# The last inverse root on GpSimd, two tiles of the second half kept channel-first to the end, and the last norm tile by tile

## The chip, the cores and the metric

The kernel runs on one core of a Trainium2 chip. The metric is the device time of one execution in microseconds. Five engines work side by side and meet at semaphores: TensorE (PE; its weight loads PEld), VectorE (DVE), ScalarE (ACT), GpSimd (POOL) and SyncE (SP), which issues the loads of x and all stores.

## The reference

Everything is fp32; x is [16, 16, 16, 128] (image, height, width, channel). `_gn` is a group norm over 32 groups of 4 channels, without scale or shift. Cut to what matters:

```python
def _L0_conv_ref(x, gamma, beta, wq, bq, wk, bk, wv, bv, wo, bo):
    mean = jnp.mean(x, axis=(1, 2), keepdims=True); var = jnp.var(x, axis=(1, 2), keepdims=True)
    xn = (x - mean) * jax.lax.rsqrt(var + EPS) * gamma + beta
    q, k, v = (einsum('bhwc,cd->bhwd', xn, w) + b for w, b in ((wq, bq), (wk, bk), (wv, bv)))
    attn = softmax(einsum('bid,bjd->bij', qf, kf) * scale, axis=2)   # rows of one image attend to each other
    out = einsum('bij,bjd->bid', attn, vf).reshape(B, H, W, C)
    return x + einsum('bhwc,cd->bhwd', out, wo) + bo

x = x + _L0_conv_ref(_gn(x), ...)
x = x + jnp.tanh(jnp.einsum('btsd,do->btso', _gn(x), W) + b)
```

## The kernel before

The 16 images are two halves of 8. A half is 2048 positions by 128 channels, cut into K = 4 tiles of 512 columns (TW = 4 columns of the picture, 128 positions each). In the transposed layout channels stand on the partitions (`xT`, `x1T`, `x1hat`, `th`); in the natural layout positions do (`x_nat`, `y_nat`). Loads and stores need the natural layout, the norms and the attention the transposed one.

For each half: the tiles are transposed, normalised (`xhat`), projected, attended, and `add_attention` adds the attention's result (PSUM, `mix`) to `base` and gives `x1T`, the input of the second layer, while DVE takes its statistics. Then comes the second group norm: `channel_moments`, `group_means` on PE, `squared_deviations`, `group_variance` on PE, `variances` (`var`), the inverse root (`rstd`), `factors` (`shift`), and `normalise`, in which DVE, ACT and POOL each take some of the 8 images (`SHARES`) and write `x1hat` in two parts of two tiles each. The dense layer and tanh follow, and x1 is added.

The last stage differs by half. For the first half `dense_transposed` holds W1 still and streams a tile of 512 columns; the result is channel-first, so ACT's tanh adds the bias as a per-partition value; `add_tanh` adds `x1T`; `output_natural` transposes the sum; a copy (`evacuate("o")` on ACT for tiles 0 and 1, `output_copy` on DVE for 2 and 3) takes it to `y_nat`. For the second half `x1_natural` transposes x1 early; `dense_bias` writes the bias into a PSUM bank, `dense` adds four products of 128 columns with `x1hat` held still, so the result is natural at once; ACT takes tanh; `result` on DVE adds the transposed x1 and writes `y_nat`. The last tile goes through in two pieces of 256 columns. SP stores each tile when its copy is done, in a fixed order.

The inverse root has two forms. For the second norm of the first half POOL raises `var` to the power -0.5 (`inverse_root(0)`). For the second norm of the second half ACT takes a square root (`roots(1, 1)`) and DVE a reciprocal. ACT's root and tanh are in different function tables; a table load stands before and after that root:

```python
            evacuate("y", th, 0)
            act.preload_act_table(ACT.Sqrt)
            evacuate("o", y_nat, 0, O_ACT[:1])
            roots(1, 1)
            act.preload_act_table(ACT.Tanh)
            normalise(1, x1T, x1hat, 1)
```

The order on each engine is the order in which its program is written, by hand. PSUM has 8 banks: six in a ring, handed on by `LAST` and `LAST_BANK` in the last stage, and two of their own (`own`). A PE job that takes a bank waits until the job before it in that bank has been read.

Of the kernel before, what the change touches and what calls it, by code (L numbers as in the profile page):

```python
# [22 lines left out]
ALU = mybir.AluOpType  # L23
ACT = mybir.ActivationFunctionType
# [19 lines left out]
O_ACT = range(0, 2)  # L44
# [12 lines left out]
OWN_BANK = {("y", 1, 0): 0, ("y", 1, 1): 1}  # L57
# [3 lines left out]
LAST = [("y", 0, 0), ("y", 0, 1), ("y", 0, 2), ("y", 0, 3), ("x1", 1, 0), ("x1", 1, 1), ("x1", 1, 2), ("o", 0, 0),  # L61
        ("o", 0, 1), ("x1", 1, 3), ("o", 0, 2), ("o", 0, 3), ("y", 1, 2), ("y", 1, 3)]
LAST_BANK = [0, 1, 2, 3, 4, 5, 2, 0, 1, 3, 0, 1, 0, 1]
# [6 lines left out]
def build(nc, x, vectors, weights, bias, out):  # L70
# [4 lines left out]
    with ExitStack() as ctx:  # L75
# [90 lines left out]
        sum_done, o_dve_read = sem("sum_done"), sem("o_dve_read")  # L166
# [16 lines left out]

        def factor(n, h):

            return rstd[n][h][:, BH:2 * BH] if n == 0 else rstd[n][h][:, 0:BH]
# [10 lines left out]
        def bank_read(stage, h, k):  # L197

            if stage == "o":
                return (read["o"], k + 1) if k in O_ACT else (o_dve_read, k + 1 - len(O_ACT))  # L200
            return read[stage], (k + 1 if stage == "x1" else tile_no(h, k))

        def pieces(h, k):

            n = 2 if (h, k) == (HALVES - 1, K - 1) else 1
            return [slice(i * TN // n, (i + 1) * TN // n) for i in range(n)]

# [6 lines left out]
        def _(sp):  # L214
# [6 lines left out]
            for h, k in ((0, 0), (0, 1), (0, 2), (1, 0), (0, 3), (1, 1), (1, 2), (1, 3)):  # L221
                for i, piece in enumerate(pieces(h, k)):
                    sem_read, count = bank_read("o" if h == 0 else "x1", h, k)
                    sp.wait_ge(sem_read, count + i)
                    sp.dma_start(tile(out_n[h], k)[:, piece], tile(y_nat[h], k)[:, piece]).then_inc(out_done, 16)
                    stores += 1
            sp.wait_ge(out_done, 16 * stores)

        @block.gpsimd
        def _(pool):  # L230
# [70 lines left out]

            constants()
# [7 lines left out]
            for h in range(HALVES):  # L310
                normalise(1, x1T, x1hat, h)

        @block.scalar
        def _(act):
# [4 lines left out]
            def evacuate(stage, to, h, tiles=range(K)):  # L319
                for k in tiles:  # L320
# [3 lines left out]
                    elif stage == "y":  # L324
                        bias_of = vec[:, B1:B1 + 1] if h == 0 else 0.0
# [38 lines left out]

            def exponentials(h):
# [32 lines left out]
            normalise(1, x1T, x1hat, 0)  # L398
            evacuate("y", th, 0)
            act.preload_act_table(ACT.Sqrt)  # L400
            evacuate("o", y_nat, 0, O_ACT[:1])
            roots(1, 1)
            act.preload_act_table(ACT.Tanh)  # L403
            normalise(1, x1T, x1hat, 1)
            evacuate("o", y_nat, 0, O_ACT[1:])
            evacuate("y", th, 1)

        @block.tensor
        def _(pe):
# [57 lines left out]

            def queries(h):
# [37 lines left out]
            def x1_natural(h, k):  # L506
                pe.wait_ge(read["mix"], tile_no(h, k))
                transposes("x1", x1T, h, k)

            def dense_transposed(h, k):  # L510
                o = take_bank("y", h, k)
                wait_normalised(1, h, k)
# [286 lines left out]
```

## Time and profile before

| what | us |
|---|---|
| median of 3 runs (lowest to highest) | 66.48 (66.46 to 66.65) |
| the profiled execution | 66.75 |
| its span in the trace | 65.0 |
| last matmul of the kernel ends | 61.2 |
| the last store is issued | 62.52 |

The span runs from the first to the last instruction in the trace; 1.7 us of the execution lie around it. All times below count from the span's start. Comparisons of two kernels are made on the execution time; what happens inside is read from the span.

### The profile page before, as it was taken

To read this page: it belongs to the slowest core of one execution; us is meant where nothing else is said; L and a number is where in the kernel's file an instruction comes from. 1 tells how busy PE (TensorE), PEld (TensorE's weight loads), DVE (VectorE), ACT (ScalarE), POOL (GpSimd) and SP (SyncE) were. 2 spreads that over 40 slices of the span, in tenths; PEclk is the share of its full clock that TensorE was granted. 3 is DMA by queue.
4 is the path that set the end of the run, shared out by engine and by line. 5 is a ranking of instruction groups with operands and counts; after the bars stand their busy time and mean duration, and the time that the engine had idled before them with its cause. 6 is when DMAs were issued, how large, how long until landed. Compare 5 with 4: busy or idle time off the path is not lost.

```text
span 65.0 us, 1202 instructions
## 1 busy us (share of the span) xinstructions
PE 57.2 (88%) x375; PEld 44.7 (69%) x376; DVE 47.9 (74%) x200; ACT 36.9 (57%) x77; POOL 31.5 (48%) x57
## 2 busy tenths in 40 slices
PE   1999958699999999999999999999999999799600
PEld 0339646495548799899845999999943785687500
DVE  0038999689799679977999434645999999987440
ACT  0703737419988089976057300979548879982500
POOL 5870030109899899202998999794000006800000
PEclk9999999999999999999999999999999999999998
DMA  0589991000000000000000000000000004039962
GB/s 0 140 299 296 303 381 76 0 0 5 0 10 0 0 0 0 0 0 5 0 0 10 5 0 0 0 0 0 0 0 0 5 0 161 5 150 329 328 244 84
DMA packets 2749, 4.61 MB, mean 71 GB/s; under 512 B 435, under 2 KB 694, under 8 KB 2742
## 3 DMA queue, kind: packets, MB, share of 16 engines
q1 hardware_dynamic: 2592, 4.52, 20.4%
q8 instruction: 3, 0.05, 0.4%
q14 instruction: 4, 0.03, 0.1%
q10 hardware_dynamic: 150, 0.01, 0.1%
HBM read 2.43 MB, written 2.10 MB: 70 GB/s over the span
## 4 chain that ended last, share of the span: by engine, by line
PE 50%; DVE 27%; ACT 10%; DMA 5%; issue 2%; ACTq 1%; DVEq 1%
DVE stats L609 12%; PE ring L490 11%; PE own L479 9%; PE ring L503 8%; PE ring L472 5%; DMA b<-bias_dram 5%; PE ring L527 3%; DVE mv L615 3%; PE own L527 3%; DVE x1T L683 3%; ACT xhat L361 2%; PE ring L420 2%; ACT L403 2%; ACT xT L331 1%; PE own L454 1%
## 5 line engine op out<-in xcount | busy, mean ns | idle before, releaser
L298 POOL TENSOR_SCALAR x1hat<-x1T,rstd,shift 128x128 f32<-128x128 f32 x10 | 5.1, 527 | 9.9 <-DVE shift L646 9.9
L286 POOL TENSOR_SCALAR base<-xT,base_affine 128x256 f32<-128x256 f32 x16 | 8.6, 562 | 0.2
L479 PEld LDWEIGHTS own<-xhat,qT 128*128 128x128 f32 x64 | 7.8, 192 | 1.0 <-issue 1.0
L479 PE MATMUL own<-xhat,qT 128*128 128x128 f32 x64 | 8.4, 280 | 0.0
L490 PE MATMUL ring<-AM,xhat 128*128 128x128 f32 x64 | 7.9, 278 | 0.0
L503 PE MATMUL ring<-probsT,v_nat 128*128 128x128 f32 x64 | 7.6, 277 | 0.0
L490 PEld LDWEIGHTS ring<-AM,xhat 128*128 128x128 f32 x64 | 7.5, 193 | 0.0
L323 ACT ACTIVATE qT<-ring,u_kq 128x512 f32<-128x512 f32 x8 | 5.4, 692 | 3.5 <-PE ring L472 3.5
L472 PE MATMUL ring<-xhat,AM 128*128 128x512 f32 x16 | 7.3, 597 | 0.1
L503 PEld LDWEIGHTS ring<-probsT,v_nat 128*128 128x128 f32 x64 | 7.3, 192 | 0.0
L534 PE MATMUL ring<-idle 128*128 128x512 bf16 x16 | 6.1, 510 | 1.4 <-POOL idle L241 1.4
L683 DVE TENSOR_TENSOR x1T<-ring,base 128x512 f32<-128x512 f32 x8 | 5.3, 689 | 2.5 <-PE ring L503 2.2
L609 DVE BATCH_NORM_STATS2 stats<-xT 128x6 f32<-128x128 f32 x32 | 6.7, 274 | 0.4 <-ACT xT L331 0.4
L275 POOL TENSOR_TENSOR base<-xhat 128x1024 f32<-128x1024 f32 x2 | 4.7, 2360 | 4.3 <-ACT xhat L361 4.3
L609 DVE BATCH_NORM_STATS2 stats<-x1T 128x6 f32<-128x128 f32 x32 | 6.6, 279 | 0.1
L331 ACT COPY xT<-ring 128x512 f32<-128x512 f32 x8 | 4.5, 597 | 3.3 <-PE ring L420 3.0
L650 DVE TENSOR_SCALAR xhat<-xT,rstd,shift 128x128 f32<-128x128 f32 x18 | 5.8, 387 | 0.1
L420 PE MATMUL ring<-ident,x_nat 128*128 128x128 f32 x32 | 5.3, 313 | 0.1
L420 PEld LDWEIGHTS ring<-ident,x_nat 128*128 128x128 f32 x32 | 4.6, 169 | 1.0 <-issue 0.4
L472 PEld LDWEIGHTS ring<-xhat,AM 128*128 128x128 f32 x16 | 2.9, 190 | 3.4 <-issue 3.2
L331 ACT COPY v_nat<-ring 128x512 f32<-128x512 f32 x8 | 4.5, 581 | 1.2 <-PE ring L490 1.0
L534 PEld LDWEIGHTS ring<-idle 128*128 128x128 bf16 x17 | 2.1, 131 | 3.3 <-issue 1.7
(113 smaller groups left out, 100.9 us busy)
## 6 DMA issues: line engine op xcount, KB each, us to landing
x_nat<-x_dram SPq DMA_DIRECT2D x8, 256.0 KB, 5.6
out_dram<-y_nat SPq DMA_DIRECT2D x7, 256.0 KB, 2.8
w_sb<-weights_dram SPq DMA_DIRECT2D x1, 320.0 KB, 5.6
out_dram<-y_nat SPq DMA_DIRECT2D x2, 128.0 KB, 2.1
vec<-vectors_dram ACTq DMA_DIRECT2D x1, 3.5 KB, 3.8
b<-bias_dram ACTq DMA_DIRECT2D x1, 1.5 KB
```

The costliest lines, as they stand in the source:

```text
L286: last = pool.tensor_scalar(of_image(base[h], b), of_image(xT[h], b), base_affine[h][:, 0, b:b + 1], base_affine[h][:, 1, b:b + 1], ALU.mu ...
L323: ins = act.activation(tile(to[h], k), bank(stage, h, k)[:, :], ACT.Identity, bias=u_kq[:, 0:1])
L331: ins = act.copy(tile(to[h], k), bank(stage, h, k)[:, :])
L420: last = pe.transpose(col(out_t, i), col(src[h], TW * k + i), ident[:, :])
L472: pe.matmul(o[:, :], AM[:, 0:C], tile(xhat[h], k), start=True, stop=True).then_inc(made["q"], 1)
L479: pe.matmul(o, col(qT[h], w), col(xhat[h], w), start=(w == 0), stop=(w == W - 1))
L490: last = pe.matmul(col(o, i), col(xhat[h], TW * k + i), AM[:, C:2 * C], start=True, stop=True)
L503: last = pe.matmul(col(o, i), col(v_nat[h], TW * k + i), probsT[h][:, :], start=True, stop=True)
L534: pe.matmul(o[:, :], idle[:, 0:P], idle[:, :], start=True, stop=True)
L609: last = dve.bn_stats(stats[n][h][:, b, part, :], of_part(src[h], b, part))
L650: last = dve.tensor_scalar(of_part(to[h], b, part), of_part(src[h], b, part), factor(n, h)[:, b:b + 1], shift[n][h][:, b:b + 1], ALU.mult, ...
L683: last = dve.tensor_tensor(tile(x1T[h], k), bank("mix", h, k)[:, :], tile(base[h], k), ALU.add)
```

## The change

Five things change, all in the last third of the program.

- The second half's last inverse root is POOL's power too (`inverse_root(1)`); ACT's root, DVE's reciprocal and both table loads go.
- Tiles 0 and 1 of the second half take the first half's way: `dense_transposed`, tanh with the bias, `add_tanh`, `output_natural`, copy (`BACK`). Tiles 2 and 3 stay natural (`NATURAL`). The very last transposed tile is made in two banks (`o`, `o_rest`), copied half by ACT and half by DVE and stored in two pieces.
- The last norm is written in three steps, tile 0, tile 1, then tiles 2 and 3 (`of_step`, `last_normalise`), and PE waits by tile (`wait_last_normalised`). The shares of the images stay 4 on DVE, 2 on ACT, 2 on POOL.
- Tile 2 of the second half's `x1T` (`K_POOL`) is made by an ACT copy out of PSUM and a POOL add, no longer by DVE.
- Three of the six sums `add_tanh` run on POOL (`SUM_POOL`), three on DVE.

```diff
+BACK = [(0, 0), (0, 1), (0, 2), (0, 3), (1, 0), (1, 1)]
+NATURAL = [(1, 2), (1, 3)]
+SUM_POOL = [(0, 0), (0, 1), (1, 0)]
+SUM_DVE = [(0, 2), (0, 3), (1, 1)]
...
@@ sync
-            for h, k in ((0, 0), (0, 1), (0, 2), (1, 0), (0, 3), (1, 1), (1, 2), (1, 3)):
+            for h, k in BACK[:4] + NATURAL:
...
+            sp.wait_ge(*bank_read("o", 1, 0))
+            sp.dma_start(tile(out_n[1], 0), tile(y_nat[1], 0)).then_inc(out_done, 16)
+            for sem_read, count, piece in ((read["o"], len(O_ACT), HALF_TILE[0]), (o_dve_read, len(O_DVE), HALF_TILE[1])):
+                sp.wait_ge(sem_read, count)
+                sp.dma_start(tile(out_n[1], 1)[:, piece], tile(y_nat[1], 1)[:, piece]).then_inc(out_done, 16)
...
@@ gpsimd
+            def last_normalise(src, to):
+                pool.wait_ge(shift_done[1][1], 1)
+                for i, shares in enumerate(LAST_SHARES):
+                    for b in shares[2]:
+                        last = pool.tensor_scalar(of_step(to[1], b, i), of_step(src[1], b, i), factor(1, 1)[:, b:b + 1],
+                                                  shift[1][1][:, b:b + 1], ALU.mult, ALU.add)
+                    last.then_inc(norm_pool[1][1], 1)
...
-            for h in range(HALVES):
-                normalise(1, x1T, x1hat, h)
+            normalise(1, x1T, x1hat, 0)
+            pool.wait_ge(mix_copied, 1)
+            pool.tensor_tensor(tile(x1T[1], K_POOL), tile(x1T[1], K_POOL), tile(base[1], K_POOL), ALU.add).then_inc(pool_added, 1)
+            for h, k in SUM_POOL[:2]:
+                add_tanh(h, k)
+            inverse_root(1)
+            last_normalise(x1T, x1hat)
+            add_tanh(*SUM_POOL[2])
@@ scalar
             normalise(1, x1T, x1hat, 0)
+            act.wait_ge(made["mix"], tile_no(1, K_POOL))
+            act.copy(tile(x1T[1], K_POOL), bank("mix", 1, K_POOL)[:, :]).then_inc(mix_copied, 1)
             evacuate("y", th, 0)
-            act.preload_act_table(ACT.Sqrt)
-            evacuate("o", y_nat, 0, O_ACT[:1])
-            roots(1, 1)
-            act.preload_act_table(ACT.Tanh)
-            normalise(1, x1T, x1hat, 1)
-            evacuate("o", y_nat, 0, O_ACT[1:])
+            output_copy(0, 0)
+            output_copy(0, 1)
+            last_normalise(x1T, x1hat)
             evacuate("y", th, 1)
+            output_copy(1, 0)
+            output_copy(1, 1, HALF_TILE[0])
@@ tensor
-            x1_natural(1, 0)
-            x1_natural(1, 1)
+            x1_natural(1, 2)
             group_means(1, 1)
-            x1_natural(1, 2)
+            x1_natural(1, 3)
+            group_variance(1, 1)
             output_natural(0, 0)
-            group_variance(1, 1)
             output_natural(0, 1)
-            x1_natural(1, 3)
-            dense_bias(1, 0)
+            pe.wait_ge(var_done[1][1], 1)
+            dense_bias(1, 2)
             output_natural(0, 2)
-            pe.wait_ge(var_done[1][1], 1)
-            dense_bias(1, 1)
-            dense(1, 0)
-            dense(1, 1)
             output_natural(0, 3)
-            dense_bias(1, 2)
+            dense_transposed(1, 0)
+            dense_transposed(1, 1)
             dense(1, 2)
             dense_bias(1, 3)
             dense(1, 3)
+            output_natural(1, 0)
+            output_natural(1, 1)
@@ vector
+                    if (h, k) == (1, K_POOL):
+                        continue
...
+                        if h == 1 and k > K_POOL:
+                            dve.wait_ge(pool_added, 1)
...
             channel_moments(1, 1)
-            add_tanh(0, 0)
             squared_deviations(1, 1)
-            add_tanh(0, 1)
             variances(1, 1)
             add_tanh(0, 2)
+            add_tanh(0, 3)
             factors(1, 1)
-            normalise(1, x1T, x1hat, 1, range(0, 1))
-            add_tanh(0, 3)
-            normalise(1, x1T, x1hat, 1, range(1, PARTS))
+            last_normalise(x1T, x1hat)
             output_copy(0, 2)
-            result(1, 0)
             output_copy(0, 3)
-            result(1, 1)
+            add_tanh(1, 1)
             result(1, 2)
             result(1, 3)
+            rest_copy(1, 1, HALF_TILE[1])
```

On DVE, from the deviations of the last norm to the end of the program, before:

```order
L621 TENSOR_TENSOR spread<-mv,own 128x8
L622 COPY group_mv<-own 128x16
L623 TENSOR_TENSOR spread<-spread 128x8
L691 TENSOR_TENSOR th<-x1T,th 128x512
L628 SCALAR_TENSOR_TENSOR var<-own,group_mv 128x8
L691 TENSOR_TENSOR th<-x1T,th 128x512
L644 RECIPROCAL rstd<-rstd 128x8
L646 SCALAR_TENSOR_TENSOR shift<-group_mv,rstd 128x8
L650 TENSOR_SCALAR x1hat<-x1T,rstd,shift 128x8x16 x4
L691 TENSOR_TENSOR th<-x1T,th 128x512
L650 TENSOR_SCALAR x1hat<-x1T,rstd,shift 128x8x16 x4
L695 COPY y_nat<-ring 128x512
```

And the same stretch now:

```order
L702 TENSOR_TENSOR spread<-mv,own 128x8
L703 COPY group_mv<-own 128x16
L704 TENSOR_TENSOR spread<-spread 128x8
L709 SCALAR_TENSOR_TENSOR var<-own,group_mv 128x8
L782 TENSOR_TENSOR th<-x1T,th 128x512 x2
L725 SCALAR_TENSOR_TENSOR shift<-group_mv,rstd 128x8
L742 TENSOR_SCALAR x1hat<-x1T,rstd,shift 128x4x16 x8
L742 TENSOR_SCALAR x1hat<-x1T,rstd,shift 128x8x16 x4
L786 COPY y_nat<-ring 128x512 x2
L782 TENSOR_TENSOR th<-x1T,th 128x512
```

No sum stands ahead of `var` any more; two sums stand between `var` and `shift`, and the norm is twelve instructions in a row, eight of them half as long.

On POOL, from the end of the second half's residual to the end of the program, before and now:

```order
L279 TENSOR_TENSOR xsum<-base 128x128
L286 TENSOR_SCALAR base<-xT,base_affine 128x16x16 x8
L292 TENSOR_TENSOR rstd<-var,minus_half 128x8
L298 TENSOR_SCALAR x1hat<-x1T,rstd,shift 128x8x16 x10
L75 UNCONDITIONAL_BRANCH
```

```order
L322 TENSOR_TENSOR rstd<-var,minus_half 128x8
L328 TENSOR_SCALAR x1hat<-x1T,rstd,shift 128x8x16 x6
L354 TENSOR_TENSOR x1T<-x1T,base 128x512
L342 TENSOR_TENSOR th<-x1T,th 128x512 x2
L322 TENSOR_TENSOR rstd<-var,minus_half 128x8
L336 TENSOR_SCALAR x1hat<-x1T,rstd,shift 128x4x16 x4
L336 TENSOR_SCALAR x1hat<-x1T,rstd,shift 128x8x16 x2
L342 TENSOR_TENSOR th<-x1T,th 128x512
```

POOL did nothing between its share of the first half's norm and its share of the second's; now four instructions, the power last, stand there, and a sum follows.

On SP, the stores (with the semaphore that each waits for), before and now:

```order
L225 DMA out_dram<-y_nat 128x512 [waits o_read] x2
L225 DMA out_dram<-y_nat 128x512 [waits o_dve_read]
L225 DMA out_dram<-y_nat 128x512 [waits x1_read]
L225 DMA out_dram<-y_nat 128x512 [waits o_dve_read]
L225 DMA out_dram<-y_nat 128x512 [waits x1_read] x2
L225 DMA out_dram<-y_nat 128x256 [waits x1_read] x2
```

```order
L249 DMA out_dram<-y_nat0 128x512 [waits o_read] x2
L249 DMA out_dram<-y_nat0 128x512 [waits o_dve_read] x2
L249 DMA out_dram<-y_nat1 128x512 [waits x1_read]
L249 DMA out_dram<-y_nat1 128x256 [waits x1_read] x2
L252 DMA out_dram<-y_nat1 128x512 [waits o_read]
L255 DMA out_dram<-y_nat1 128x256 [waits o_read]
L255 DMA out_dram<-y_nat1 128x256 [waits o_dve_read]
```

The two pieces of tile 3 (`x1_read` x2) were the last to go; now three more stores, 512 KB, stand behind them.

## Rows read from the trace of the kernel before

**Rows 1.** The chain that ended last, its final stretch: start us, us, what.

```profile
50.79 0.72 DVE mv L615 x8
...
52.91 0.59 ACT y_nat L331
...
53.62 1.28 ACT L403
...
54.92 0.89 ACT x1hat L361 x2
...
55.90 2.02 PE own L527 x16
...
61.20 0.39 ACT th L327
...
61.69 0.42 DVE y_nat L701
```

**Rows 2.** PE's matmuls in order of time: start us, us, line, operation, out<-in, count.

```profile
46.97 3.60 PE L513 MATMUL ring<-x1hat,w_sb 128*128 128x512 f32 x8
...
58.60 1.16 PE L527 MATMUL ring<-w_sb,x1hat 128*128 128x128 f32 x8
...
60.01 1.16 PE L527 MATMUL ring<-w_sb,x1hat 128*128 128x128 f32 x8
```

**Rows 3.** DVE in order of time, where it makes the last two tiles of x1T.

```profile
47.79 1.29 DVE L683 TENSOR_TENSOR x1T<-ring,base 128x512 f32<-128x512 f32 x2
49.11 0.29 DVE L609 BATCH_NORM_STATS2 stats<-x1T 128x6 f32<-128x128 f32 x1
```

**Rows 4.** DVE in order of time, from the last variance to the norm.

```profile
53.03 0.17 DVE L628 SCALAR_TENSOR_TENSOR var<-own,group_mv 128x8 f32<-128x8 f32 x1
53.12 0.68 DVE L691 TENSOR_TENSOR th<-x1T,th 128x512 f32<-128x512 f32 x1
...
53.95 0.17 DVE L646 SCALAR_TENSOR_TENSOR shift<-group_mv,rstd 128x8 f32<-128x8 f32 x1
54.15 1.17 DVE L650 TENSOR_SCALAR x1hat<-x1T,rstd,shift 128x128 f32<-128x128 f32 x4
```

**Rows 5.** POOL in order of time: one add, the power, its last share of a norm.

```profile
32.89 1.27 POOL L278 TENSOR_TENSOR base<-base 128x512 f32<-128x512 f32 x1
...
39.88 1.67 POOL L292 TENSOR_TENSOR rstd<-var,minus_half 128x8 f32<-128x8 f32 x1
...
54.21 1.00 POOL L298 TENSOR_SCALAR x1hat<-x1T,rstd,shift 128x128 f32<-128x128 f32 x2 [9.62 <-DVE shift L646]
```

**Rows 6.** POOL and DVE side by side: order of time; two lines' durations, min/median/max ns.

```profile
19.42 2.08 POOL L278 TENSOR_TENSOR base<-base 128x512 f32<-128x512 f32 x2
...
55.20 0.96 POOL L298 TENSOR_SCALAR x1hat<-x1T,rstd,shift 128x128 f32<-128x128 f32 x1
...
55.24 0.68 DVE L691 TENSOR_TENSOR th<-x1T,th 128x512 f32<-128x512 f32 x1
...
L662 DVE SCALAR_TENSOR_TENSOR base_affine<-rstd,ones x2: 158/328/498, 20.2 to 28.4; 128x8 f32<-128x8 f32 x2
...
L676 DVE SCALAR_TENSOR_TENSOR probs<-probs,row,ones x2: 351/352/352, 26.9 to 41.3; 128x128 f32<-128x128 f32 x2
```

**Rows 7.** SP's DMA issues in order of time, and the stores' time from issue to landing.

```profile
3.11 1.97 SPq L219 DMA_DIRECT2D x_nat<-x_dram  x4
...
62.14 0.33 SPq L225 DMA_DIRECT2D out_dram<-y_nat  x1
...
62.52 0.43 SPq L225 DMA_DIRECT2D out_dram<-y_nat  x1
...
DMA to landing us min/median/max: 2.0/2.7/4.2
```

**Rows 8.** A stretch of 0.5 us: busy time of each engine, granted clock, DMA share, GB/s.

```profile
60.00:60.50 0.50, 0.50 (x5) 0.49 (x5) 0.00 (x1) 0.39 (x1) 0.00 (x0) 1.00 1.10 361
```

**Rows 9.** ACT in order of time: its last piece of the first half's norm.

```profile
45.91 0.49 ACT L361 ACTIVATE x1hat<-x1T,shift,rstd 128x128 f32<-128x128 f32 x1
```

More of the change, by code:

```diff
@@ L182, in of_part, with of_step @@
             return of_image(t, b)[:, part * WP:(part + 1) * WP, :]
+        def of_step(t, b, i):
+            first, last = ((0, TW), (TW, WP), (WP, W))[i]
+            return of_image(t, b)[:, first:last, :]
         def factor(n, h):
@@ L300, in normalise, with add_tanh @@
                     last.then_inc(norm_pool[n][h], 1)
+            def last_normalise(src, to):
[5 more added lines that the diff above has]
+                    last.then_inc(norm_pool[1][1], 1)
+            def add_tanh(h, k):
+                pool.wait_ge(read["y"], tile_no(h, k))
+                pool.tensor_tensor(tile(th[h], k), tile(x1T[h], k), tile(th[h], k), ALU.add).then_inc(sum_pool, 1)
             constants()
@@ L363, in normalise, with last_normalise, output_copy @@
                     last.then_inc(norm_act[n][h], 1)
+            def last_normalise(src, to):
+                act.wait_ge(shift_done[1][1], 1)
+                for i, shares in enumerate(LAST_SHARES):
+                    for b in shares[1]:
+                        last = act.activation(of_step(to[1], b, i), of_step(src[1], b, i), ACT.Identity,
+                                              bias=shift[1][1][:, b:b + 1], scale=factor(1, 1)[:, b:b + 1])
+                    last.then_inc(norm_act[1][1], 1)
+            def output_copy(h, k, piece=slice(0, TN)):
+                act.wait_ge(made["o"], BACK.index((h, k)) + 1)
+                act.copy(tile(y_nat[h], k)[:, piece], bank("o", h, k)[:, piece]).then_inc(read["o"], 1)
             def exponentials(h):
@@ L657, in normalise, with last_normalise @@
                     normalise_images(n, src, to, h, part, SHARES[n][h][0]).then_inc(norm_dve[n][h], 1)
+            def last_normalise(src, to):
+                dve.wait_ge(shift_done[1][1], 1)
+                for i, shares in enumerate(LAST_SHARES):
+                    for b in shares[0]:
+                        last = dve.tensor_scalar(of_step(to[1], b, i), of_step(src[1], b, i), factor(1, 1)[:, b:b + 1],
+                                                 shift[1][1][:, b:b + 1], ALU.mult, ALU.add)
+                    last.then_inc(norm_dve[1][1], 1)
             def base_factors(h):
@@ L690, in add_tanh, with rest_copy @@
                 dve.wait_ge(read["y"], tile_no(h, k))
[L691 removed]
+                dve.tensor_tensor(tile(th[h], k), tile(x1T[h], k), tile(th[h], k), ALU.add).then_inc(sum_dve, 1)
             def output_copy(h, k):
[L694 removed]
+                dve.wait_ge(made["o"], BACK.index((h, k)) + 1)
                 dve.tensor_copy(tile(y_nat[h], k), bank("o", h, k)[:, :]).then_inc(o_dve_read, 1)
+            def rest_copy(h, k, piece):
+                dve.wait_ge(made["o"], len(BACK) + 1)
+                dve.tensor_copy(tile(y_nat[h], k)[:, piece], bank("o_rest", h, k)[:, piece]).then_inc(o_dve_read, 1)
             def result(h, k):
[L698 removed]
+                dve.wait_ge(made["x1"], NATURAL.index((h, k)) + 1)
                 for i, piece in enumerate(pieces(h, k)):
```

70 lines of the change are left out of this document (49 added, 21 removed).

## The prediction, before the change was run

> **What bounds the kernel now.** I read the chain that ended last first, because it says which engine each stretch hangs on, and then each engine's rows in order of time at those places. The reader is to see in the chain [rows 1] that after DVE's moments (done at 51.51) the end hangs on ACT: a copy, the root, a table load of 1.28, then two pieces of the norm until 55.81. Only then does PE start the second half's dense tiles (55.90). From there PE sets the pace up to 61.2; tanh, the sum of the last piece and its store follow. I cut this stretch at four marks, with their times before: `var` starts at 53.03 and `shift` at 53.95 [rows 4]; PE starts the dense layer of tile 2 at 58.60 [rows 2]; the last store is issued at 62.52 [rows 7]. The span ends at 65.0. The change touches each interval between the marks, so the sum goes mark by mark.
>
> **Up to `var`: -0.70.** Before, DVE made tiles 2 and 3 of x1T in 1.29 and its statistics began at 49.11 [rows 3]. One add instead of two needs 0.68, as the DVE sum of that size in [rows 4], so they begin at 48.5: -0.61. The cover for the moved tile: ACT is free at 46.40 [rows 9], its copy out of PSUM takes 0.59 [rows 1], POOL's add of 512 columns 1.27 [rows 5], with 0.1 between them the tile is there at about 48.4. That is 0.1 before it is needed; if it is later, the statistics wait by as much. From 51.51 to `var` another 0.1 goes (bounds 0 and 0.2), as no sum stands ahead of it on DVE any more; the 1.5 between are mostly PE's two small products and their steps, which stay. `var` starts at 52.33.
>
> **From `var` to `shift`: +1.30.** Before this took 0.92 [rows 4], the root and the reciprocal included; the first table load lay earlier, beside other work. Now: `var` itself 0.17, 0.09 until POOL starts (as from 54.12 to 54.21 [rows 4, 5]), the power 1.67 [rows 5], 0.1 to DVE: 2.03. So the power is dearer than what it replaces, though 1.28 of table load go; that load hid behind nothing for ACT, but DVE and POOL were already at the norm during it.
>
> To this comes a wait. The DVE sum that stands behind `var` starts 0.09 after it [rows 4] and reads two SBUF tiles for some 0.68; POOL's power is issued in the middle of it, at 52.6. What two-input instructions do to each other shows in [rows 6]: `base_affine` of 8 columns took 158 ns alone and 498 ns when it started at 20.2, beside POOL's adds of 19.42 to 21.50; and POOL's piece of the norm at 55.20 took 0.96 instead of 0.50 when a DVE sum began 0.04 behind it. So the power can lose nothing, or the 0.5 that is left of the sum when it is issued. I take 0.2, near the middle: POOL's instructions seem to need the port only some time after their start, since the DVE sum at 55.24 got ahead of a POOL piece that had started first. `shift` starts at 54.56 and the interval is 2.23 long. `probs` speaks the other way: it reads two SBUF tiles too, started at 41.3 while the power (39.88 to 41.55 [rows 5]) was in its last 0.2, and took its usual 351 ns [rows 6]. The Trainium skill (SBUF — State Buffer, "Who interferes with whom") makes it a lock of the ports that VectorE and GpSimd share, held for the whole instruction, with VectorE taking part when both its inputs are in SBUF; `base_affine` agrees with that and `probs` does not. By that rule strictly, the sums and the power would go one after the other and the total below would be +1.2; by `probs` alone it would be +0.18.
>
> **From `shift` to the dense layer of tile 2: -1.60.** Before 4.65. Now tile 0 needs four half pieces on DVE and two on POOL. A whole piece takes 0.29 on DVE (1.17 for four [rows 4]) and 0.50 on POOL [rows 5]; a half piece lies between half of that and all of it. I take 0.21 and 0.40, nearer to the whole, since an 8-column instruction already lasts 0.17 [rows 4]. DVE starts 0.20 after `shift`, so tile 0 is ready at +1.1 and PE starts at +1.2 (before at +1.95). A transposed dense tile takes PE 0.9 (3.60 for four [rows 2]). Two make 3.0. Tiles 2 and 3 are normalised at 0.20 + 0.84 + 0.84 + 1.17 = 3.05. PE starts tile 2 at +3.05. Bounds: with half pieces at half price PE alone sets 2.7, at full price DVE 3.7. The product of tiles 0 and 1 on PE is no dearer than before, but their 0.44 each of transposes back move behind tile 3, off this interval.
>
> **From there to the last store's issue: +1.28.** Before 3.92. Up to the second piece of tile 3 nothing changes: same products 1.41 apart [rows 2], same two tanh pieces, same two sums. Before, that piece's store was the last. Now SP has three more to issue behind it. Issues in a row cost 0.33 (a store alone), 0.38 (62.14 to 62.52) or 0.49 (four loads in 1.97) [rows 7]; I take 0.43: 1.28 for three, last issue at +5.2. Their data are no later: PE's eight transposes end near +3.45, ACT copies tile 0 after its tanh pieces (+3.75) and the half of tile 1 by +4.0, DVE its half by +4.2 behind its two sums. Bounds +1.0 and +1.5. POOL's sum for tile 0 (1.27, from about +0.1) and DVE's for tile 1 are done long before PE asks.
>
> **Landing: +0.10.** A store needs 2.0 alone and 2.7 for 256 KB [rows 7]. Four tiles, 1 MB, now go from +2.6 on; at the 361 GB/s of [rows 8] they take 2.9, so the last byte cannot leave much before +6.2, close to what the issue allows. I take 0.1, bounds 0 and 0.4.
>
> **The sum.** -0.70 + 1.30 - 1.60 + 1.28 + 0.10 = +0.38. The span goes from 65.0 to 65.4, the profiled execution from 66.75 to 67.13. That execution lies 0.27 above the median of the runs, so against the median I expect 66.48 + 0.38 = 66.86, rounded to 66.85. About 0.3%, 0.2 us here, is what a measurement of this kernel can tell from no change.
>
> **The rivals.**
>
> *The power is quicker than its row (faster).* The 1.67 is one record of one instruction. Its only reader, DVE's `shift`, stood behind `probs` in DVE's program, which ran from 41.3 for 0.35 [rows 6], past the recorded end of 41.55; so the trace does not show when the result was usable. The bound from below is POOL's 0.50 for any small piece [rows 5]. Halfway, 1.1, and no wait for the port: 0.38 - 0.57 - 0.2 = -0.39, 66.1. It decides from a power of 1.3 downwards. The Trainium skill (Perfetto Trace Analysis, "GPSIMD Engine Instruction") calls a GpSimd span in a profile unreliable and wants spacing of starts instead. No row here has that spacing for the power. Against: the recorded end of a POOL add is where a held DVE instruction went on, 19.42 and 1.27 [rows 5] against 20.2 and 0.498 [rows 6].
>
> *No wait and quick issues (no change).* The power slips past the sum, and stores in a row are issued 0.38 apart: 0.38 - 0.2 - 0.15 = +0.03, 66.5. For it: `probs` beside the power. Against: the piece at 55.20.
>
> *The sums and the power in turn (slower by much).* If the power holds the port throughout, or comes behind both sums, `shift` follows two sums and the power: 52.33 + 0.09 + 1.29 + 1.67 = 55.4, 0.84 later than in my sum: +1.2, 67.7. For it: `base_affine`, held to the end of POOL's add. Against: `probs`.
>
> **How the numbers follow.** Main course 0.42, with a range of its own of 66.6 to 67.1; quick power 0.22; no wait and quick issues 0.22; in turn 0.14. The range goes from 66.05 to 67.6: it leaves out about 0.1 below, of the quick power, and 0.08 above. Faster: 0.22 and 0.04 of the no-wait case, 0.26. Same: 0.18 of that case and 0.07 of the main course, 0.25. Slower: 0.35 and 0.14, 0.49.
>
> **What the changed profile would show.** `var` at 52.3, no idle DVE between its add and the statistics. Then the power's start at 52.6 and its length, and `shift` at 54.5: an end before 54.0 makes the first rival right, after 55 the last. PE's first transposed dense tile of the second half 1.2 after `shift`, tile 2 at 3.05. Five stores issued in a row at the end, some 0.43 apart, with their copies done before. I would be wrong if half pieces cost POOL as much as whole ones and beside DVE more, if the wait for POOL's add of tile 2 holds up the statistics, or if the last stores wait for copies and not for SP.

## The result: slower by 1.7 us, beyond the range

| kernel | median us (lowest to highest, runs) |
|---|---|
| before | 66.56 (66.46 to 67.67, 4) |
| changed | 68.34 (68.18 to 69.30, 4) |

The ratio of the changed kernel's time to that of the kernel before is 1.026, interval 1.0227 to 1.0293: slower by 1.5 to 1.95 us. The forecast was 66.85, its range ended at 67.6. The likeliest direction came, the size did not.

Some executions of these kernels take 1.5% and more longer at a lower granted clock; ratios and intervals are taken from the others alone, so they need not be those of the medians (in e1 and e2 below only one such run was left, hence no ratio), and the profiled execution of the changed kernel is one of the long ones, 69.3 us with a span of 67.6 where the others have spans near 66.6. So start times are not compared with those of before; I count from a mark that both have, the start of PE's dense layer of the first half, 46.97 before [rows 2] and 48.21 now. Everything behind this mark repeats to about 0.02 in a second profile of the changed kernel (e5 below), up to the landing of the last store.

The changed kernel in order of time, from the mark on (start us, us, engine, line, operation, out<-in, count, and in brackets the idle time before and what ended it):

```profile
48.19 1.27 POOL L354 TENSOR_TENSOR x1T<-x1T,base 128x512 f32<-128x512 f32 x1 [2.34 <-ACT x1T L460]
48.21 3.60 PE L586 MATMUL ring<-x1hat,w_sb 128*128 128x512 f32 x8
...
49.03 0.69 DVE L772 TENSOR_TENSOR x1T<-ring,base 128x512 f32<-128x512 f32 x1
...
49.76 1.64 DVE L690 BATCH_NORM_STATS2 stats<-x1T 128x6 f32<-128x128 f32 x8
...
51.44 0.71 DVE L696 BATCH_NORM_AGGREGATE mv<-stats 128x2 f32<-128x12 f32 x8
...
53.56 0.17 DVE L709 SCALAR_TENSOR_TENSOR var<-own,group_mv 128x8 f32<-128x8 f32 x1 [0.48 <-PE own L520]
53.65 1.29 DVE L782 TENSOR_TENSOR th<-x1T,th 128x512 f32<-128x512 f32 x2
53.81 2.03 POOL L322 TENSOR_TENSOR rstd<-var,minus_half 128x8 f32<-128x8 f32 x1 [1.27 <-DVE var L709]
...
55.87 0.17 DVE L725 SCALAR_TENSOR_TENSOR shift<-group_mv,rstd 128x8 f32<-128x8 f32 x1 [0.94 <-POOL rstd L322]
...
56.08 2.94 DVE L742 TENSOR_SCALAR x1hat<-x1T,rstd,shift 128x64 f32<-128x64 f32 x12
56.15 2.77 POOL L336 TENSOR_SCALAR x1hat<-x1T,rstd,shift 128x64 f32<-128x64 f32 x6 [0.31 <-DVE shift L725]
...
57.18 1.10 PE L586 MATMUL ring<-x1hat,w_sb 128*128 128x512 f32 x2 [1.39 <-DVE x1hat L742]
...
59.07 1.16 PE L610 MATMUL own<-w_sb,x1hat 128*128 128x128 f32 x8
```

These rows answer to [rows 1 to 5]. `var` comes 5.35 after the mark (before 6.06), `shift` 2.31 after `var` (before 0.92), the dense layer of tile 2 3.20 after `shift` (before 4.65). The chain that ended last now runs through POOL where ACT's root and table load stood in [rows 1]:

```profile
53.56 0.18 DVE var L709
...
53.81 2.04 POOL rstd L322
...
55.87 0.18 DVE shift L725
```

The end of SP's program, against [rows 7], in order of time; the last line is the time from issue to landing of the last two stores (min/median/max us):

```profile
61.69 0.33 SPq L249 DMA_DIRECT2D out_dram<-y_nat  x1
...
62.61 0.33 SPq L249 DMA_DIRECT2D out_dram<-y_nat  x1
...
62.99 0.44 SPq L249 DMA_DIRECT2D out_dram<-y_nat  x1
63.48 0.45 SPq L252 DMA_DIRECT2D out_dram<-y_nat  x1
63.97 0.94 SPq L255 DMA_DIRECT2D out_dram<-y_nat  x2
...
DMA to landing us min/median/max: 2.7/2.8/2.8
```

The second piece of tile 3 is issued at 62.99, 3.92 after PE's start on tile 2, as before. Three issues stand behind it, 0.49 apart; the last, at 64.46, is 1.47 later than where the kernel before was done issuing, and its bytes need 2.73 to land where they needed 2.12 (this number, and those of landing in the table below, come from the last semaphore event of the stores). In stretches of 0.5 us, against [rows 8] (behind the engines: granted clock, DMA share, GB/s):

```profile
60.50:61.00 0.50, 0.50 (x5) 0.50 (x5) 0.44 (x2) 0.36 (x1) 0.00 (x0) 1.00 1.06 385
...
62.00:62.50 0.50, 0.50 (x5) 0.27 (x3) 0.34 (x1) 0.50 (x3) 0.00 (x0) 1.00 0.09 25
62.50:63.00 0.50, 0.01 (x1) 0.00 (x0) 0.50 (x3) 0.50 (x2) 0.00 (x0) 1.00 0.94 365
63.00:63.50 0.50, 0.00 (x0) 0.00 (x0) 0.25 (x1) 0.08 (x1) 0.00 (x0) 1.00 0.56 197
63.50:64.00 0.50, 0.00 (x0) 0.00 (x0) 0.00 (x0) 0.00 (x0) 0.00 (x0) 1.00 0.80 260
64.00:64.50 0.50, 0.00 (x0) 0.00 (x0) 0.00 (x0) 0.00 (x0) 0.00 (x0) 1.00 0.82 277
64.50:65.00 0.50, 0.00 (x0) 0.00 (x0) 0.00 (x0) 0.00 (x0) 0.00 (x0) 1.00 1.03 385
...
65.50:66.00 0.50, 0.00 (x0) 0.00 (x0) 0.00 (x0) 0.00 (x0) 0.00 (x0) 0.56 0.93 283
```

From 60.5 to 62.0 the DMA engines move the last two tiles of the first half, stand nearly empty until 62.5 and then move about 1 MB by 66.05: half of the whole output leaves in the last 3.5 us, behind the last matmul (62.5). They are not full all that time: from 63.0 to 64.5 the share is 0.56 to 0.82, with a pause between one piece and the next, so up to there the issues set the pace; only from 64.5 on do the engines have work without a gap. All engines but SP have been idle since 63.24.

### The profile page after: what moved, and what is told of

It reads as the page before. It is cut to its first block, busy times and chain, and to the rows that moved or that the text cites. A ratio compares the mean times of both kernels' runs of the same rounds, so it can differ in the third digit from the quotient of the medians.

```text
span 67.6 us, 1184 instructions
## 1 busy us (share of the span) xinstructions
PE 57.0 (84%) x361; PEld 43.5 (64%) x362; DVE 46.4 (69%) x200; ACT 36.3 (54%) x79; POOL 38.9 (58%) x64
## 4 chain that ended last, share of the span: by engine, by line
PE 59%; DVE 10%; DMA 9%; ACT 5%; POOL 4%; SPq 2%; issue 2%; DVEq 1%; POOLq 0%
PE ring L557 11%; PE ring L570 11%; DMA w_sb<-weights_dram 9%; PE own L546 8%; PE ring L586 7%; PE ring L539 5%; PE ring L481 3%; POOL rstd L322 3%; SPq L240 2%; DVE stats L690 2%; ACT xhat L409 2%; PE ring L617 2%; PE own L520 2%; PE ring L610 2%; PE own L610 2%
## 5 line engine op out<-in xcount | busy, mean ns | idle before, releaser
L772 DVE TENSOR_TENSOR x1T<-ring,base 128x512 f32<-128x512 f32 x7 | 4.7, 690 | 2.5 <-PE ring L570 2.2
L481 PEld LDWEIGHTS ring<-ident,x_nat 128*128 128x128 f32 x32 | 4.1, 161 | 2.8 <-DMA x_nat<-x_dram 2.5
L586 PE MATMUL ring<-x1hat,w_sb 128*128 128x512 f32 x10 | 4.7, 600 | 1.4 <-DVE x1hat L742 1.4
```

Of the source, the lines that this page charges most:

```text
L481: last = pe.transpose(col(out_t, i), col(src[h], TW * k + i), ident[:, :])
L586: pe.matmul(o[:, :], w_sb[:, W1], tile(x1hat[h], k), start=True, stop=True).then_inc(made["y"], 1)
```

## The experiments

The theory to be tested (A): the time goes in the last third, by the power, which is longer than the root it replaces and waits besides behind a DVE sum, and by the stores, which all come at the end. Its main rival (B): the change disturbs the beginning of the program, where the profile of the changed kernel was late. Inside A a rival for the end of the program (A2): not SP's issues but the bytes set the landing. Every kernel below computes the whole reference.

All runs in one table, each as the profile shows it, intervals in us: from the mark to `var`, on to `shift`, on to the dense layer of tile 2, on to the last store's issue, on to its landing, and from the mark to the end of the span.

| kernel | to `var` | `shift` | tile 2 | last issue | landed | mark to end |
|---|---|---|---|---|---|---|
| before | 6.06 | 0.92 | 4.65 | 3.92 | 2.12 | 18.06 |
| changed | 5.35 | 2.31 | 3.20 | 5.39 | 2.73 | 19.37 |
| e5, changed again | 5.37 | 2.31 | 3.20 | 5.37 | 2.61 | 19.24 |
| e1, power alone | 6.07 | 2.30 | 4.16 | 3.91 | 3.11 | 19.94 |
| e2, sums ahead of `var` | 5.99 | 1.93 | 3.17 | 5.37 | 2.69 | 19.53 |
| e3, other order at the end | 5.35 | 2.30 | 3.20 | 7.35 | 2.45 | 21.05 |
| e4, two stores from ACT | 5.36 | 2.31 | 3.18 | 4.41 | 3.88 | 19.54 |
| e10, one store less | 5.36 | 2.31 | 3.19 | 4.89 | 3.14 | 19.28 |
| e6, root, two tiles transposed | 5.36 | 1.51 | 4.07 | 5.35 | 2.68 | 19.36 |
| e7, power, all natural | 5.57 | 2.31 | 3.56 | 3.91 | 2.45 | 18.20 |
| e11, e7 again | 5.57 | 2.31 | 3.56 | 3.92 | 2.69 | 18.43 |
| e8, root, all natural | 5.58 | 1.51 | 4.44 | 3.91 | 2.25 | 18.08 |
| e9, e8 with one sum and one transpose moved | 5.36 | 0.91 | 5.05 | 3.91 | 2.12 | 17.74 |

The runs were made on three chips (e1 to e4, e5 to e8, e9 to e11), where the kernel before itself scattered more: 66.67 to 68.97, 66.90 to 70.84 and 66.45 to 72.02 us. So the ratios there have wide intervals, and kernels run together are also set against one another.

### e1: the power alone

In the kernel before, only the root is replaced:

```diff
-            act.preload_act_table(ACT.Sqrt)
             evacuate("o", y_nat, 0, O_ACT[:1])
-            roots(1, 1)
-            act.preload_act_table(ACT.Tanh)
@@ gpsimd
+            inverse_root(1)
@@ vector, factors
-                    if h == HALVES - 1:
-                        step(dve.reciprocal(r[:, 0:BH], r[:, 0:BH]))
```

> The kernel before, with one part of the change alone: the last inverse root by POOL's power, without ACT's root, the table loads and DVE's reciprocal. Theory A (the power is dearer than what it replaces, and waits for the DVE sum that runs beside it): the power is recorded with about 2.0 us, shift starts near 55.4 instead of 53.95, ACT joins the norm at once, PE starts the second half's dense layer near 56.8 instead of 55.9, and the time is 67.4, 0.9 above before. Theory B (the power costs nothing net, since the table load it removes held ACT back as long; the loss of the whole change lies elsewhere): 66.5, no change.

Measured: 70.56 us median (68.94 to 72.18, 4 runs, without a ratio; the kernel before 66.67 to 68.97).

```profile
53.34 0.17 DVE L626 SCALAR_TENSOR_TENSOR var<-own,group_mv 128x8 f32<-128x8 f32 x1
...
53.43 0.68 DVE L687 TENSOR_TENSOR th<-x1T,th 128x512 f32<-128x512 f32 x1
53.59 2.02 POOL L292 TENSOR_TENSOR rstd<-var,minus_half 128x8 f32<-128x8 f32 x1 [8.69 <-DVE var L626]
...
55.64 0.17 DVE L642 SCALAR_TENSOR_TENSOR shift<-group_mv,rstd 128x8 f32<-128x8 f32 x1 [1.53 <-POOL rstd L292]
```

`shift` comes 2.30 after `var`, 1.39 later than before; 0.49 of this is won back, since ACT no longer loads a table when the norm starts, so tile 2 is 0.90 late: the power costs 0.9 on the path, by itself. That it costs nothing is refuted. The mark to the end grew by more, 1.88, because the landing took 3.11 instead of 2.12. That second part was not foreseen. The copies of the first half's last tiles now stand behind the norm, so their stores come closer to the last ones; that this made the landing longer is not shown, as it is one profile and landings scatter by themselves (e7 and e11 below).

### e2: the two sums ahead of `var`

```diff
-            variances(1, 1)
             add_tanh(0, 2)
             add_tanh(0, 3)
+            variances(1, 1)
```

> The changed kernel with DVE's two sums that stood between var and shift put ahead of var, so that nothing of DVE reads two SBUF tiles while POOL takes the power. Theory A (the power of 2.03 was 1.67 and a wait of 0.36 for DVE's first sum): the record of the power falls back to 1.67; var starts 0.8 later, shift 0.45 later than in the changed kernel, time 68.65. Rival (a power whose start was not queued simply takes 2.0): the record stays at 2.0, shift 0.8 later, time 69.0.

Measured: 70.71 us median (68.23 to 72.80, 4 runs, without a ratio). What it was for is in the power's own record. The line L322 (min/median/max ns of its two instructions, one for each half), first here, then in the changed kernel:

```profile
L322 POOL TENSOR_TENSOR rstd<-var,minus_half x2: 1652/1656/1661, 41.3 to 54.9; 128x8 f32<-128x8 f32 x2
```

```profile
L322 POOL TENSOR_TENSOR rstd<-var,minus_half x2: 1659/1845/2031, 41.1 to 53.8; 128x8 f32<-128x8 f32 x2
```

With no DVE sum beside it the power takes 1.65, with one 2.03: the 0.37 go with the sum, as the expectation said of a wait. Moving the sums gains nothing, since `var` then comes 0.64 later and `shift` 0.26 later.

### e3: another order at the end

Tiles 0 and 1 are transposed back, copied and stored ahead of tile 3 (PE shown; ACT, DVE and SP follow the same order):

```diff
             dense(1, 2)
+            output_natural(1, 0)
+            output_natural(1, 1)
             dense_bias(1, 3)
             dense(1, 3)
-            output_natural(1, 0)
-            output_natural(1, 1)
```

> The changed kernel with another order at the end: tiles 0 and 1 of the second half are transposed back, copied and stored before the dense layer of tile 3, whose two pieces are again the last stores. Theory A (the tail costs three more issues in a row on SP and a full DMA queue behind them): last issue near 5.1 after PE starts tile 2 instead of 5.4, landing 2.1 after the issue instead of 2.75, time 67.3, 0.9 below the changed kernel. Rival (the loss lies in the beginning of the kernel, where the changed kernel's runs show a lower granted clock, and the tail is only moved): 68.1.

Measured: 69.42 us (68.56 to 69.74, 4 runs), ratio 1.0272, interval 1.0126 to 1.0418. It did not help. PE, and one issue of SP, in order of time:

```profile
57.84 1.16 PE L613 MATMUL own<-w_sb,x1hat 128*128 128x128 f32 x8
...
59.16 0.66 PE L484 MATMUL ring<-ident,th 128*128 128x128 f32 x4 [0.17 <-POOL th L344]
...
60.32 0.44 PE L602 MATMUL ring<-ident,th 128*128 128x128 f32 x2 [0.17 <-DVE y_nat L789]
...
61.00 1.16 PE L613 MATMUL ring<-w_sb,x1hat 128*128 128x128 f32 x8
61.14 2.53 SPq L249 DMA_DIRECT2D out_dram<-y_nat  x1
```

Tile 3 starts 3.16 after tile 2 where it starts 1.41 after it in the changed kernel (59.07, 60.48): its place in PE's program is now behind POOL's sum for tile 0 and behind a copy that frees a bank. And one store's issue occupied SP for 2.53, so that the next ones came late. While it lasted, a transfer of 16 KB was under way on the queue that the profile calls instruction (q8), from 61.35 to 63.30, and the issue ended 0.37 behind it; the last section comes back to this. So this run says little of the order by itself.

### e4: two of the last stores from ACT's queue

```diff
-            sp.wait_ge(*bank_read("o", 1, 0))
-            sp.dma_start(tile(out_n[1], 0), tile(y_nat[1], 0)).then_inc(out_done, 16)
@@ scalar
             output_copy(1, 1, HALF_TILE[0])
...
+            act.dma_start(tile(out_n[1], 0), tile(y_nat[1], 0)).then_inc(out_done, 16)
...
+            act.dma_start(tile(out_n[1], 1)[:, HALF_TILE[0]], tile(y_nat[1], 1)[:, HALF_TILE[0]]).then_inc(out_done, 16)
```

> The changed kernel with two of the last three stores (tile 0 and ACT's half of tile 1) issued by ACT from its own queue, beside SP. Theory A1 (SP's issues in a row, 0.49 each, set the end): the last issue comes 0.9 earlier and the time falls by as much, 67.3. Rival A2 (the DMA engines are full then, and the 1 MB of the last four tiles sets the end): the issues come earlier but the landings hardly do, 67.9. Rival B (the beginning): 68.1.

Measured: 68.19 us (67.91 to 70.62, 4 runs), ratio 1.0157, interval 1.0072 to 1.0242. The last issues of ACT and SP in order of time:

```profile
61.60 0.46 ACTq L469 DMA_DIRECT2D out_dram<-y_nat  x1
...
61.84 0.45 SPq L253 DMA_DIRECT2D out_dram<-y_nat  x1
```

and its stretches of 0.5 us (last two numbers: DMA share, GB/s):

```profile
61.00:61.50 0.50, 0.00 (x0) 0.00 (x0) 0.50 (x2) 0.42 (x2) 0.00 (x0) 1.00 1.16 311
61.50:62.00 0.50, 0.00 (x0) 0.00 (x0) 0.09 (x1) 0.00 (x0) 0.00 (x0) 1.00 0.98 193
62.00:62.50 0.50, 0.00 (x0) 0.00 (x0) 0.00 (x0) 0.00 (x0) 0.00 (x0) 1.00 1.11 221
```

The last issue came 0.98 earlier, the landing none: 4.41 and 3.88 make 8.29, the changed kernel's 5.39 and 2.73 make 8.12. The DMA engines' share stays at 0.98 or more in every stretch from 60.5 to 64.0. That is what the rival A2 expected, but the test is not a clean one. In this profile SP's issue of the first half's last store took 1.17 instead of 0.33, so part of that store was still under way when the last four tiles came: from 2.9 after PE's start on tile 2 to the end the engines moved 1.29 MB, in the changed kernel 1.08. And at a share near 1 they moved only 193 to 221 GB/s between 61.5 and 62.5. So it is shown that earlier issues did not bring an earlier landing here, not that the 1 MB alone holds the end. The Trainium skill (DMA: Bandwidth & Descriptors, "Issuing engines are not separate DMA queues") says that DMAs of different issuing engines run on the same 16 DMA engines and that a second issuer saves only issue time; this run agrees, with 0.98 saved at the issue and nothing at the landing.

### e10: the last transposed tile in one store

ACT copies all of tile 1, and one store of 256 KB takes the place of two of 128 KB:

```diff
-            output_copy(1, 1, HALF_TILE[0])
+            output_copy(1, 1)
@@ vector
-            rest_copy(1, 1, HALF_TILE[1])
```

> The changed kernel with the last transposed tile in one bank, one copy on ACT and one store of 256 KB instead of two banks, two copies and two stores. If pieces of 128 KB cost the end (one issue more, and rows of 1 KB for which the DMA engines move less): last issue 0.5 earlier, last landing 0.3 earlier, 0.3 below the changed kernel. If only the 1 MB counts: same.

Measured: 68.14 us (67.57 to 72.86, 12 runs), ratio 1.017, interval 1.0108 to 1.0232. The last issue and its time to landing:

```profile
62.32 0.46 SPq L255 DMA_DIRECT2D out_dram<-y_nat  x1
...
DMA to landing us min/median/max: 3.1/3.1/3.1
```

One issue less: the last is 0.50 earlier, and its landing takes 0.41 longer. From tile 2's start to the landing it is 8.03, against 8.12 and 7.98 in the two profiles of the changed kernel. That is what was expected if only the 1 MB counts. But this profile has the same delay as e4: the issue of the first half's last store took 1.10, and 1.26 MB moved in the end instead of 1.08. So the number of pieces is not cleared either; what stays is that one issue less bought nothing.

### e5 and e6: the changed kernel again, and with ACT's root

e5 is the changed kernel unaltered, on another chip. e6 gives it back the root with its table loads; as ACT is then busy with a load, DVE takes 5 and POOL 3 of the 8 images of tiles 0 and 1:

```diff
-LAST_SHARES = [(range(0, 4), range(4, 6), range(6, BH)), (range(0, 4), range(4, 6), range(6, BH)),
+LAST_SHARES = [(range(0, 5), (), range(5, BH)), (range(0, 5), (), range(5, BH)),
@@ scalar
+            act.preload_act_table(ACT.Sqrt)
+            roots(1, 1)
             output_copy(0, 0)
             output_copy(0, 1)
+            act.preload_act_table(ACT.Tanh)
```

> The changed kernel once more, as the one to compare the next three with, for a profile without the late start of its first one. By theory A (all of the loss lies behind the first attention of the second half) its marks, counted from PE's start on the second half's attention product, are those of the first profile: var +9.0, shift +11.3, dense layer of tile 2 +14.5, last issue +19.9, last landing +22.6, against +9.7, +10.7, +15.3, +19.2, +21.3 before; time 1.4 to 1.7 above before. By theory B (a lower granted clock at the beginning, with this program and not with that before) PE's start itself lies later than 43.3 in a profile that is not disturbed.

> The changed kernel with the inverse root back on ACT and DVE, both table loads included; ACT has no share in the norm of tiles 0 and 1 (DVE takes 5 images, POOL 3), so that the second load has time. Theory A (the power costs 1.4 on the path): shift comes 0.8 after var instead of 2.3, tile 2 of the dense layer starts 1.2 earlier than in the changed kernel, and since the tail hangs on that start the time falls by 1.2. Rival (the end is set by the bytes to be stored, so an earlier start only waits longer there): 0.4 or less below the changed kernel.

Measured: e5 68.60 us (68.18 to 70.04, 6 runs), ratio 1.0172, interval 1.009 to 1.0253; e6 68.30 us (67.72 to 71.04, 12 runs), ratio 1.0116, interval 1.0063 to 1.0169. e5 repeats the intervals of the first profile. In e6 `shift` comes 0.80 earlier, but tile 2 no earlier (1.51 and 4.07 make 5.58, against 5.51). PE in order of time:

```profile
55.17 1.10 PE L590 MATMUL ring<-x1hat,w_sb 128*128 128x512 f32 x2 [0.96 <-POOL x1hat L336]
...
56.56 1.10 PE L590 MATMUL own<-x1hat,w_sb 128*128 128x512 f32 x2 [0.29 <-POOL x1hat L336]
```

Both transposed tiles wait for POOL's three images. What the root wins, the missing ACT share gives back: without the power, the norm by tile has one engine less.

### e7 and e11: the changed kernel with all tiles natural

The power, the norm by tile and the moved sums stay; tiles 0 and 1 go the way of the kernel before:

```diff
-BACK = [(0, 0), (0, 1), (0, 2), (0, 3), (1, 0), (1, 1)]
-NATURAL = [(1, 2), (1, 3)]
+BACK = [(0, 0), (0, 1), (0, 2), (0, 3)]
+NATURAL = [(1, 0), (1, 1), (1, 2), (1, 3)]
@@ tensor
-            dense_transposed(1, 0)
-            dense_transposed(1, 1)
+            dense(1, 0)
+            dense(1, 1)
...
-            output_natural(1, 0)
-            output_natural(1, 1)
```

> The changed kernel (with the power) with tiles 0 and 1 of the second half dense in the natural layout as before; tile 2 by ACT and POOL, the sums on POOL and the norm by tile stay. Theory A (the transposed tiles' three stores behind the last piece cost 1.5 of issues and 0.65 of landing): last issue 3.9 after PE starts tile 2 instead of 5.4, landing 2.1 to 2.4 later; time 1.8 to 2.1 below the changed kernel, 0.3 below before. Rival (the stores crowd together in either layout): 1 below the changed kernel at most.

> The kernel of e7 once more (natural tiles, the power), beside e9 on one chip. Its marks are those of e7: shift +11.55, tile 2 +15.1, last landing +21.4 to 21.5; its time within 0.3 of before. If theory A holds for e9, it is 0.6 above e9.

Measured: e7 66.79 us (66.34 to 71.52, 6 runs), ratio 0.9871, interval 0.9788 to 0.9955; e11, on another chip, 67.12 us (66.56 to 71.44, 12 runs), ratio 0.9966, interval 0.9919 to 1.0013. Against the transposed kernels of the same calls, the lowest runs are 1.84 apart (e5 68.18) and 1.01 apart (e10 67.57).

```profile
54.82 0.17 DVE L718 SCALAR_TENSOR_TENSOR shift<-group_mv,rstd 128x8 f32<-128x8 f32 x1 [0.93 <-POOL rstd L315]
...
56.08 2.05 PE L601 MATMUL own<-w_sb,x1hat 128*128 128x128 f32 x16 [0.43 <-DVE x1hat L735]
```

Tile 2 starts only 0.6 later from the mark (11.44 against 10.86), since natural tiles also start as soon as their share of the norm is done; the stores then leave one by one, and from tile 2 to the landing it is 6.37 and 6.61 instead of 8.0 to 8.1. Nearly the whole loss of the change goes with the transposed way of two tiles. The power, which alone put tile 2 0.90 late in e1, is paid for here by the moved sums, the tile made by ACT and POOL and the norm by tile: tile 2 starts 11.44 after the mark, before 11.63.

### e8 and e9: natural tiles and ACT's root

e8 is e7 with the root as in e6. e9 is e8 with one of DVE's two sums moved behind the first step of the norm, and one of PE's x1 transposes moved behind the group means:

```diff
             add_tanh(0, 2)
-            add_tanh(0, 3)
             factors(1, 1)
-            last_normalise(x1T, x1hat)
+            last_normalise(x1T, x1hat, range(0, 1))
+            add_tanh(0, 3)
+            last_normalise(x1T, x1hat, range(1, 3))
@@ tensor
             x1_natural(1, 0)
-            x1_natural(1, 1)
             group_means(1, 1)
+            x1_natural(1, 1)
```

> Both: ACT's root with its table loads, and tiles 0 and 1 natural; tile 2 by ACT and POOL, the sums on POOL and the norm by tile stay from the change. If the two costs add (theory A): shift at 53.2 on the scale of the trace of before (53.95 there), tile 2 of the dense layer at 57.0 to 57.4 (58.6), last issue 61, and the time is 1.2 to 1.5 below before: 65.1. Rival (PSUM banks: tile 2's bank waits for ACT's copy of the first half's tile 2, which stands behind the second table load and ACT's piece of the norm): 0.5 below before.

> The kernel of e8 (ACT's root, natural tiles) with DVE's reciprocal and shift taken out from behind two sums: one sum stands ahead of them, the other behind the norm of tile 0; and one transposed x1 tile instead of two ahead of the group means on PE. Theory A (in e8 the reciprocal waited 0.87 for the two sums, and var came 0.2 late): var at +9.0 from PE's start on the second half's attention product (9.25 in e8), shift at +10.1 (10.76), tile 2 of the dense layer at +14.4 to 14.6 (15.20), last landing at +20.7 (21.36), time 0.6 below e8 and 0.7 below before. Rival (ACT's second table load and its piece of the norm, or POOL's three images a tile, hold PE up in any case): tile 2 at +15.0, 0.2 below e8.

Measured: e8 67.02 us (66.38 to 69.53, 12 runs), ratio 0.9945, interval 0.9896 to 0.9994; e9 66.75 us (66.11 to 66.91, 6 runs), ratio 0.9878, interval 0.9812 to 0.9944. First e8, then e9, in order of time:

```profile
52.81 1.28 DVE L781 TENSOR_TENSOR th<-x1T,th 128x512 f32<-128x512 f32 x2
52.93 0.21 ACT L394 ACTIVATE rstd<-var 128x8 f32<-128x8 f32 x1
...
54.01 0.20 DVE L722 RECIPROCAL rstd<-rstd 128x8 f32<-128x8 f32 x1
```

```profile
53.22 0.20 DVE L722 RECIPROCAL rstd<-rstd 128x8 f32<-128x8 f32 x1
...
53.73 4.25 POOL L329 TENSOR_SCALAR x1hat<-x1T,rstd,shift 128x64 f32<-128x64 f32 x8 [2.22 <-DVE shift L724]
...
54.80 0.68 DVE L782 TENSOR_TENSOR th<-x1T,th 128x512 f32<-128x512 f32 x1
...
55.73 1.13 PE L605 MATMUL own<-w_sb,x1hat 128*128 128x128 f32 x8 [0.20 <-POOL x1hat L329]
```

e8 fell short of what was expected: `shift` was to come 0.75 earlier than before and came 0.11 later. The root is done at 53.14, and the reciprocal stands until 54.01 behind two sums, 0.87. e9 takes one of them away, and `shift` is back at 0.91 (before 0.92) after `var`. Tile 2 then starts 11.31 after the mark (before 11.63): less was won than `shift` gained. POOL's third piece of the norm, of 0.47 in e8, took 1.06 beside DVE's moved sum (54.52 to 55.58 in the trace), and PE's first natural tile, which waits for it, starts 2.28 after `shift` (in e8 1.67). From the mark to the end e9 is 0.32 shorter than the kernel before, and it is the best version here by that measure: it keeps from the change the moved sums, the tile made by ACT and POOL and the norm by tile, and leaves the power and the transposed way out. Its fastest run, 66.11, is below the fastest of the kernel before on the same chip, 66.45. By how much it is faster, one comparison does not settle: the program of e7 gave 0.9871 once and, as e11, 0.9966.

## Why the prediction was wrong, step by step

The five terms, against the profile of the changed kernel:

| step | predicted | measured |
|---|---|---|
| up to `var` | -0.70 | -0.71 |
| `var` to `shift` | +1.30 | +1.39 |
| `shift` to tile 2 | -1.60 | -1.45 |
| to the last issue | +1.28 | +1.47 |
| landing | +0.10 | +0.61 |
| sum | +0.38 | +1.31 |

**Up to `var`: held.** The statistics begin 1.55 after the mark (before 2.14), POOL's add ends at 49.46, ahead of need, and from the moments' end to `var` it is 1.41 instead of 1.52.

**`var` to `shift`: held within 0.1.** The power took 2.03, of which 0.37 are the wait, where 0.2 was taken. The rule of the Trainium skill (SBUF — State Buffer, "Who interferes with whom"), that a VectorE instruction with both inputs in SBUF and a GpSimd instruction that reads SBUF lock each other out, agrees with the power's wait: 1.65 without a sum, 2.03 beside one. The other direction did not show: the second sum started at 54.25, 0.60 behind the first, while the power ran, and took its usual 0.69. The third rival, sums and power in turn, would have brought `shift` 3.07 after `var`; it came after 2.31. That its 67.7 is nearest to the result is chance. The first rival falls too: the power's span was no artefact. Its reader `shift`, which waited for nothing else here, started 0.02 after the recorded end. The doubt about GpSimd spans (the Trainium skill, Perfetto Trace Analysis, "GPSIMD Engine Instruction") was not borne out for this instruction.

**`shift` to tile 2: 0.15 short.** PE's first tile came 1.31 after `shift` instead of 1.2. DVE's twelve pieces took 2.94; less the 1.17 of four whole ones [rows 4] that is 0.22 for a half piece, where 0.21 was taken.

**To the last issue: 0.19 too low.** Issues in a row came 0.49 apart, not 0.43.

**Landing: the step that failed.** The prediction put the landing at 0.1, with 0.4 as the upper bound, because four tiles that "go from +2.6 on" at 361 GB/s cannot leave "much before +6.2, close to what the issue allows". Measured were +0.61 and, in e5, +0.49. Its sum does not come out as written: 2.6 and 2.9 make +5.5. The 0.7 that it has more is not named there; it is near the 0.8 that passed here between the first of these issues, indeed at +2.6 (61.69 against 59.07), and its bytes, from 62.5 on. From there until +6.9 the engines moved some 300 GB/s, not 361, pauses included. Single packets followed until +7.6, and the last landing came at +8.12.

Which part of this the issues set and which the bytes is only partly shown. Up to 64.5 the engines paused between the pieces, so the issues set the pace. The bulk of the last store was through 1.5 after its issue, nearly as before (1.4); the last packets came 2.2 after it, before 1.5. Why they came so late stays open. In e4 and e10 earlier issues brought no earlier landing, but both had a delayed store in the way. The landing time by itself scatters, from 2.45 to 2.69 between two profiles of e7's program, so the +0.61 alone is soft. Firm is what it makes with the issues: from tile 2 to the landing 7.98 to 8.30 in e4, e5, e6, e10 and the changed kernel, 6.04 before. That is 1.9 to 2.3 where the prediction had 1.38, and with natural tiles (e7, e11) all but 0.3 to 0.6 of it is gone. More basically, the prediction never asked whether the transposed way should make tiles 0 and 1 the last to leave. It counted three issues, where the price was those and 512 KB that before had left beside PE's work and now left behind it.

**What is not accounted for.** The terms make +1.31, which alone would put the time at 67.8, beyond the range. The first comparison gave +1.5 to +1.95, the second, e5, +0.6 to +1.7 (1.009 to 1.0253 on 66.56). What is above 1.31 in the first would have to lie ahead of the mark. Theory B is not borne out as a cause: the mark lies at 48.21 and 48.23 in the two profiles of the changed kernel, but at 46.57, 46.58, 46.64 and 46.98 in e4, e10, e6 and e3, and at 48.63 in e2, whose first two thirds are the same program; before it lies at 46.97. Why that beginning varies, and whether it does so more often in the changed kernel, stays open.

## What to carry to other kernels

Before an output tile is moved to the end of a program, add up the bytes that then leave behind the last matmul, and not only their issues: here fewer or earlier issues alone brought no earlier landing, and leaving the tiles in the natural layout did. A removed table load counts only by what waited for it; the instruction that replaces the function on another engine counts in full when it stands on the path, with its wait for what runs beside it. Where one kernel changes five things, try them apart: here the best kernel keeps three.

## What the runs showed that I had not expected

- The wait between POOL and DVE was one-sided: the power lost 0.37 to a DVE sum that had started 0.16 ahead of it, the next DVE sum lost nothing to the power. Beside a POOL sum it is otherwise: in e3 a DVE sum that began at 58.66, during POOL's sum of 57.84 to 59.11, took 1.00 instead of 0.68.
- SP's issue of one store, 0.33 alone and 0.45 in a row, took 0.61 to 1.25 once in each of e2, e4, e7, e8, e10 and e11, and 2.53 in e3. Each time one transfer of 16 KB on the profile's queue `instruction` had started before the issue's end, and the issue ended 0.32 to 0.39 behind that transfer. In the other profiles, but for e1, the transfer falls between two issues; in e1 an issue of 0.33 stood beside it and was not longer. So the issue seems to wait for that transfer, which these profiles suggest and no run here tests.
- DMA engines at a full share moved from 193 GB/s (e4, 61.50 to 62.00) to 385 GB/s (changed, 64.50 to 65.00). A high share is not a high rate.
